# A third slot for the gathered tokens of a mixture-of-experts layer, and gathers issued three experts ahead

**Profiler page.** One profiled execution on the slowest core, in us unless ns is written; L12 is line 12 of the kernel. 1 busy time (PEld: TensorE's weight loads), 2 busy tenths in 40 slices (PEclk: granted clock), 3 DMA queues, 4 the chain that ended last, 5 costly groups with the idle time before them and its releaser, 6 DMA issues. The chain is left out here.

```text
span 2122.1 us, 48726 instructions
## 1 busy us (share of the span) xinstructions
PE 1680.1 (79%) x20202; PEld 1191.4 (56%) x20202; DVE 1307.3 (62%) x3381; ACT 798.0 (38%) x1730; POOL 212.5 (10%) x221
## 2 busy tenths in 40 slices
PE   3467988897888898989888888888897853188786
PEld 2345665665666666666566666665666532145444
DVE  4575858585867677777777677867684434822001
ACT  2133444444444444535353535453544431021110
POOL 2010101000000000000000010101010000133332
PEclk7578888888878788979797969796978876588888
DMA  4002030303030303030303121221212036011221
GB/s 128 6 2 56 10 65 12 75 2 74 2 75 2 74 2 75 2 75 10 66 14 63 31 45 33 42 48 28 50 21 61 10 65 188 9 33 23 38 40 20
DMA packets 73762, 88.79 MB, mean 42 GB/s; under 512 B 12448, under 2 KB 66928, under 8 KB 69360
## 3 DMA queue, kind: packets, MB, share of 16 engines
q1 hardware_dynamic: 67296, 76.62, 16.1%
q0 software_dynamic: 6144, 8.52, 2.5%
q10 hardware_dynamic: 144, 0.88, 0.1%
HBM read 60.70 MB, written 25.30 MB: 41 GB/s over the span
## 5 line engine op out<-in xcount | busy, mean ns | idle before, releaser
L911 DVE TENSOR_TENSOR T<-T,tmp 128x30 f32<-128x30 f32 (+14 forms) x480 | 177.4, 370 | 14.5
L913 DVE TENSOR_TENSOR tmp<-A,T 128x30 f32<-128x30 f32 (+14 forms) x480 | 158.0, 329 | 13.0
L1628 DVE TENSOR_TENSOR y<-ps,bdn 128x256 f32<-128x256 f32 x32 | 13.5, 421 | 207.2 <-PE ps L1697 207.2
L1205 PE MATMUL psB<-St,QgT 128*32 128x128 f32 x512 | 101.5, 334 | 39.6 <-DVE St L933 37.3
L1266 PE MATMUL psB<-w,gel 128*128 128x256 f32 x512 | 114.8, 382 | 13.3 <-ACT gel L653 13.3
L1006 DVE TENSOR_REDUCE nmax<-psX 128x2 f32<-128x512 f32 x176 | 116.2, 685 | 13.2 <-PE psX L1313 10.0
L923 DVE TENSOR_TENSOR U<-U,psB 32x256 f32<-32x256 f32 x128 | 53.3, 416 | 113.9 <-PE psB L1208 113.3
L1259 PE MATMUL psB<-oT,w 128*128 128x256 f32 x512 | 115.3, 384 | 0.7 <-ACT oT L644 0.7
L495 POOL TENSOR_TENSOR bg<-gt,gam 128x32 f32<-128x32 f32 x16 | 4.0, 252 | 1106.3 <-DVE gam L876 1106.3
L1266 PEld LDWEIGHTS psB<-w,gel 128*128 128x128 f32 x512 | 96.0, 190 | 30.3 <-ACT gel L653 17.9
L1313 PE MATMUL psX<-k_stack,q_stack 128*128 128x256 bf16 x352 | 94.9, 389 | 19.2 <-DMA q_stack<-q_scratch 9.6
(11 more groups left out here) (293 smaller groups left out, 3914.7 us busy)
## 6 DMA issues: line engine op xcount, KB each, us to landing
q_stack<-q_scratch SPq DMA_DIRECT2D x128, 128.0 KB, 5.1
k_stack<-k_scratch SPq DMA_DIRECT2D x32, 384.0 KB, 5.3
k_scratch<-k_parts SPq DMA_DIRECT2D x96, 64.0 KB
q_scratch<-q_parts SPq DMA_DIRECT2D x96, 64.0 KB
wdn<-in_L_ffn_W_down SPq DMA_DIRECT2D x8, 640.0 KB
token_table<-hx SPq DMA_DIRECT2D x16, 264.0 KB, 2.2
xt<-in_x SPq DMA_DIRECT2D x16, 256.0 KB, 4.0
k_stack<-k_scratch SPq DMA_DIRECT2D x16, 256.0 KB, 6.1
```

What stands on the lines that cost most here:

```text
L911: ca.note(TT(T[:, s + 1:C, 0:m], T[:, s + 1:C, 0:m], t3, ALU.subtract))
L913: ca.note(TT(t3, A[:, s + 1:C, s:s + 1].broadcast_to([P, n, m]), T[:, s:s + 1, 0:m].broadcast_to([P, n, m]), ALU.mult))
L1205: mm(psB[own, 1, n * D + hg * P:n * D + (hg + 1) * P], QgT[:, n, hg, own], St[:, hg, :], start=(n == 0 and hg == 0), stop=False)
```

**Timings so far.**

| what | value |
|---|---|
| median of three runs | 2135.09 us (2128.74 to 2136.5) |
| the profiled execution's own time | 2123.96 us |
| span of its trace | 2122.1 us |
| mean granted TensorE clock over the span | 0.81 |
| TensorE matmuls busy | 1680.1 us, 79% of the span |
| VectorE busy | 1307.3 us, 62% |
| ScalarE busy | 798.0 us, 38% |
| GpSimd busy | 212.5 us, 10% |

**Computes.**

```python
logits = xf @ Wr + br
Sm = softmax(logits, axis=-1)
G_t, idx_t = top_k(Sm.T, n_tok // E)          # each expert picks its 512 tokens
tokens = xf[idx]                              # gather
mid = silu(einsum('keh,ehf->kef', tokens, W_up[group]) + b_up[group])
out = einsum('kef,efh->keh', mid, W_down) + b_down
y = zeros_like(xf).at[idx].add(G[..., None] * out)   # scatter-add
```

**Modification.**

`tok` gets three slots in place of two, with a semaphore for each. Before the loop GpSimd issues the gathers for experts 0, 1 and 2; within it, the gather for expert e+3 is issued behind the scatter of expert e. All readers of `tok` take slot e % 3.

```diff
+    TB = 3
-    tok = sb("tok", [P, 2, NSLOT, ROW])
+    tok = sb("tok", [P, TB, NSLOT, ROW])
...
-    gathered = [sem(f"gathered{k}") for k in range(2)]
+    gathered = [sem(f"gathered{k}") for k in range(TB)]
...
         def gather(e):
             pool.wait_ge(idx_ready, e + 1)
-            if e >= 2:
-                pool.wait_ge(y_ready, e - 1)
+            if e >= TB:
+                pool.wait_ge(y_ready, e - TB + 1)
             for r in range(NSLOT):
                 pool.indirect_dma_start(
-                    out=tok[:, e % 2, r, :], ...).then_inc(gathered[e % 2], 16)
-
-        gather(0)
+                    out=tok[:, e % TB, r, :], ...).then_inc(gathered[e % TB], 16)
+
+        for e in range(TB):
+            gather(e)
         for e in range(E):
-            if e + 1 < E:
-                gather(e + 1)
             pool.wait_ge(y_ready, e + 1)
             if e:
                 pool.wait_ge(added, 16 * NSLOT * e)
             for r in range(NSLOT):
                 pool.indirect_dma_start(out=out_rows, ..., compute_op=ALU.add).then_inc(added, 16)
+            if e + TB < E:
+                gather(e + TB)
...
         def turn(e):
-            pe.wait_ge(gathered[e % 2], 16 * NSLOT * (e // 2 + 1))
+            pe.wait_ge(gathered[e % TB], 16 * NSLOT * (e // TB + 1))
```

More of the change, by code:

```diff
@@ L1497, in gather @@
             pool.wait_ge(idx_ready, e + 1)
-            if e >= 2:
-                pool.wait_ge(y_ready, e - 1)
+            if e >= TB:
+                pool.wait_ge(y_ready, e - TB + 1)
             for r in range(NSLOT):
                 pool.indirect_dma_start(
-                    out=tok[:, e % 2, r, :], out_offset=None, in_=table,
-                    in_offset=bass.IndirectOffsetOnAxis(ap=idx[:, e, r:r + 1], axis=0)).then_inc(gathered[e % 2], 16)
-        gather(0)
+                    out=tok[:, e % TB, r, :], out_offset=None, in_=table,
+                    in_offset=bass.IndirectOffsetOnAxis(ap=idx[:, e, r:r + 1], axis=0)).then_inc(gathered[e % TB], 16)
+        for e in range(TB):
+            gather(e)
         for e in range(E):
-            if e + 1 < E:
-                gather(e + 1)
             pool.wait_ge(y_ready, e + 1)
@@ L1628, in _ @@
                 c.link(TT(y[:, e % 2, r, :], ps[:, 6 + r // 2, r % 2 * D:(r % 2 + 1) * D], bdn[:, e, :], ALU.add))
-                last = TS(y[:, e % 2, r, :], y[:, e % 2, r, :], tok[:, e % 2, r, D + e:D + e + 1], None, ALU.mult)
+                last = TS(y[:, e % 2, r, :], y[:, e % 2, r, :], tok[:, e % TB, r, D + e:D + e + 1], None, ALU.mult)
             last.then_inc(y_ready, 1)
@@ L1671, in turn @@
                 for c in range(KC):
-                    last = tr(ps[:, c, r * P:(r + 1) * P], tok[:, e % 2, r, c * P:(c + 1) * P], ident)
+                    last = tr(ps[:, c, r * P:(r + 1) * P], tok[:, e % TB, r, c * P:(c + 1) * P], ident)
             last.then_inc(tokT_ps, 1)
```

**Estimate beforehand.** The second phase was taken as bound by a loop through GpSimd, the DMA queue and TensorE, and otherwise by TensorE's own work. 2135.1 less 35.4 gives 2099.7, called 2100 us, range 2091 to 2110.

**Effect.** Faster: a run takes 2.5% less time than it did.

| | before | after |
|---|---|---|
| median | 2134.01 us (4 runs, 2128.74 to 2136.5) | 2078.84 us (4 runs, 2067.97 to 2091.45) |
| span of the trace | 2122.1 us | 2080.0 us |
| first gather's issue to the end | 2122.1 - 1847.03 = 275.1 us | 2080.0 - 1854.66 = 225.3 us |

The ratio is 0.9746 with a 95% interval of 0.9696 to 0.9797: 55.2 us less by the medians, where 34 (2134.0 less the forecast 2100) were forecast. The traces put 49.7 us (275.1 - 225.3, from unrounded times) behind the first gather's issue. The two profiled executions differ by only 42 us because in this one the part ahead of that issue, in which nothing was changed, took 7.6 us longer. In the five traces of this study that issue falls at 1847, 1855, 1859, 1861 and 1851 us, so the 5 us by which the medians' 55.2 exceed the traces' 49.7 are no more than this part's own scatter.

What follows compares the result with a forecast made beforehand.

Steps and rivals of the forecast that it cites:

- TensorE's six waits for the gathers go, 35.4 us: Second phase: all six TensorE waits for the next expert's gather vanish with the third slot, 35.4 us less.
- The round falls to TensorE's 26.9 us of work: Second phase: each round falls from 33.8 us to the 26.9 us counted as TensorE's work.
- TensorE ran without gaps at 0.91 before, so its pace stays: Gapless TensorE work (27.32 of 28.00 us) had clock 0.91, no lower than with gaps, so the old pace was expected.
- The rival: a TensorE without pauses is granted less clock: Six rounds' 160 us of work at 0.67 instead of 0.87: 48 us more, 2148 us; chance of slower 0.02.
- No new wait: Second-phase rounds: nothing waits instead; down needs the last activation, 0.7 us, which the turning covers.
- The first gather and the last scatter stay on the path as they are: Second phase: the first gather and the last scatter remain on the path unchanged; no size was given.

**Why the prediction was wrong in size.**

The prediction said 2100 us, 2091 to 2110; the kernel took 2078.84. The direction was right and larger than forecast.

- *TensorE's six waits for the gathers go, 35.4 us.* Right. From the second expert's turn (the transposing of its gathered tokens) to the start of the last expert's up (its multiplication by the up weights) TensorE was idle for 35.4 us before and not at all after. (The prediction took the end of the stretch that it read, 2082 us, for the last expert's turn; that turn starts at 2067 us, and 2082 is the start of its up.) It is the order of issue that did it: with the third slot but the gathers where they were before, the kernel took 2135.76 us (ratio 1.0005), and with two slots but the gather ahead of the scatter 2087.6 us (ratio 0.9767), its part from the first gather's issue on as short as the changed kernel's (224.8 and 225.3 us).
- *The round falls to TensorE's 26.9 us of work.* This is the step that failed. 26.9 us was busy time, and busy time is not work at full pace: it held, behind each wait, 4.7 us at a mean granted clock of 0.50 to 0.56. The new round is 24.2 us, all busy, at a clock of 1.00. From the second expert's turn to the start of the last expert's up the same 698 matmuls took 171.8 us before and 157.1 us after, 14.7 us that the sum left out. By parts: six turns went from 1.97 to 1.02 us each (5.7 us), and the six downs (the multiplications by the down weights) from 79.5 to 70.5 us together (9.0 us).
- *TensorE ran without gaps at 0.91 before, so its pace stays.* Wrong reading of a mean over a stretch, the first expert's. It also began right after a wait: its clock was 0.50 up to 1865 us and 1.00 from 1867 to 1889. The 0.91 was the mean of a half-clock start and a full-clock rest, not the pace of gapless work. The full pace stood in the same trace: the second expert's turn, which waited for nothing, took 1.02 us, and the down after it 11.76.
- *The rival: a TensorE without pauses is granted less clock.* It had the sign reversed: the 0.67 that it supposed for work without pauses was granted in no such stretch of the trace after, which has 1.00 over 157.1 us. The Trainium skill, page "TensorE: Matmul & The Clock Gate", section "HAM oscillation — how this bites in real kernels", describes a kernel in which every wait for a DMA drops the gate, so that each next tile starts cold. This case's traces agree: 0.50 to 0.56 over the 4.7 us after each of the six waits, 1.00 over the 157.1 us of the same work once they are gone.
- *No new wait.* Right: the row numbers that a gather now needs come in time, and behind the wait for the first gather only two waits of 1.2 and 0.8 us for ScalarE stop TensorE.
- *The first gather and the last scatter stay on the path as they are.* Right: 11.5 us from the first gather's issue to its turn in both traces, 15.1 and 15.0 us from the last scatter's first issue to the end.

The main cause of the outcome: gathers issued early enough took the wait out of every round, and that removed both the 35.4 us of idle time and 14.7 us of half-clock work behind it, 50.1 us together. The second part was shown by itself: with the waits left in place but filled with spare matmuls, the kernel before took 2119.09 us (ratio 0.9943, 0.9925 to 0.9961), with turns of 1.09 instead of 1.97 us behind five of the six waits. The remaining 5 us between 50.1 and the medians' 55.2 are not placed by any trace; the part ahead of the first gather, where nothing was changed, differs by about 14 us at most between the traces of the five kernels.

**What to carry to other kernels.**

Six waits of TensorE of 4.6 to 6.9 us cost their own length and then the half clock behind them, here 35.4 us and 14.7 us; where spare matmuls left only 1.5 to 1.9 us of idle, no half clock followed. Price the removal of a long wait with durations taken at full clock (of the turning's matmuls the shortest, 272 ns, where the median was 421 ns; or the one turn that followed no wait, 1.02 us where the others took 1.97), not with busy time that follows the same wait. Where an in-order queue issues both loads and stores, first ask whether a load can move ahead of the store; here that alone, with two buffers, gave the whole gain behind the first gather (224.8 us to the end, as against 225.3 with three), and the third buffer alone gave none.

**What the runs showed of the hardware.**

- In the run that filled each wait with spare matmuls, the clock did not follow the mere presence of a gap. After 1.81 us of idle behind 5.18 us of spare matmuls the turn took 1.09 us, and so it did after 1.54 and 1.55 us of idle behind 3.17 us of them; but after 2.35 us of idle behind 3.17 us of them it took 1.97 us. Whether the length of the gap or the point at which it fell made the difference was not told apart.
- Issuing an indirect DMA on GpSimd took longer where VectorE wrote its one-hots (the 0/1 tables that give the row numbers) at the same time: a round's first scatter issue took 3.68 us in the rounds with one-hots beside it and 1.62 us in those without. Where the gather stood ahead of the scatter, with two slots, its first issue took 2.47 to 2.50 us in the three rounds with one-hots and 1.02 us in the three without, and the scatter behind it 1.62 us. After the change the longer issues hid behind TensorE; before it, these rounds waited 6.9 us instead of 4.6. The cause of the slowdown itself was not tested.
